# The result of an expert tile computed between the halves of the next tile's first layer

### Which function is being tuned?

```python
logits = jnp.einsum('bsd,de->bse', x, Wg) + bg
topk_vals, topk_idx = jax.lax.top_k(logits, K)          # K = 2 of E = 8
topk_w = jax.nn.softmax(topk_vals, axis=-1)
...
h = jnp.einsum('bsd,edf->bsef', x, W1) + b1             # D = 256, 2*DFF = 1024
a, g = jnp.split(h, 2, axis=-1)
act = jax.nn.silu(a) * g
expert_out = jnp.einsum('bsef,efd->bsed', act, W2) + b2
return jnp.einsum('bse,bsed->bsd', weights_per_expert, expert_out)
```

### What was edited?

On TensorE, ScalarE and VectorE the second layer of tile t - 1 and its scaling are moved from behind tile t's four blocks to between its blocks 1 and 2. TensorE reads the tile's expert number once more per tile. After the last tile's blocks 2 and 3 nothing is left on TensorE but that tile's own `results`. GpSimd's and the DMA queue's streams are unchanged.

```diff
-            def hidden(t, s, e):
-
-                pe.wait_ge(xs_in[s], 16 * ((t - s) // 2 + 1) if isinstance(t, int) else t * 8 + (16 - 8 * s))
-                for m in range(FA):
+            def hidden(t, s, e, blocks=range(FA)):
+
+                if 0 in blocks:
+                    pe.wait_ge(xs_in[s], 16 * ((t - s) // 2 + 1) if isinstance(t, int) else t * 8 + (16 - 8 * s))
+                for m in blocks:
...
-            with pe.Fori(1, (NT - 3) // 2) as j:
-                hidden(2 * j + 1, 1, expert(2 * j + 1))
-                results(2 * j, 0, expert(2 * j))
-                hidden(2 * j + 2, 0, expert(2 * j + 2))
-                results(2 * j + 1, 1, expert(2 * j + 1))
-            t = NT - 3
-            hidden(t + 1, 1, expert(t + 1))
-            results(t, 0, expert(t))
-            hidden(t + 2, 0, expert(t + 2))
-            results(t + 1, 1, expert(t + 1))
-            results(t + 2, 0, expert(t + 2))
+            def pair(t, s):
+
+                e = expert(t)
+                hidden(t, s, e, range(FA // 2))
+                results(t - 1, 1 - s, expert(t - 1))
+                hidden(t, s, expert(t), range(FA // 2, FA))
+
+            pair(1, 1)
+            pair(2, 0)
+            with pe.Fori(1, (NT - 1) // 2) as j:
+                pair(2 * j + 1, 1)
+                pair(2 * j + 2, 0)
+            results(NT - 1, 0, expert(NT - 1))
...
-            def tile(t, s):
+            def tile(t, s, between=False):
                 e = ve.value_load(tabe[0:1, bass.ds(t, 1)], min_val=0, max_val=E - 1)
                 for m in range(FA):
+                    if between and m == FA // 2:
+                        result(t - 1, 1 - s)
                     ve.wait_ge(sil_done, FA * t + m + 1)
...
             with ve.Fori(2, (NT - 1) // 2) as j:
-                tile(2 * j, 0)
-                result(2 * j - 1, 1)
-                tile(2 * j + 1, 1)
-                result(2 * j, 0)
-            tile(NT - 1, 0)
-            result(NT - 2, 1)
+                tile(2 * j, 0, between=True)
+                tile(2 * j + 1, 1, between=True)
+            tile(NT - 1, 0, between=True)
             result(NT - 1, 0)
```

More of the change, by code:

```diff
@@ L1015, in _ @@
             tile(0, 0)
[L1016 to L1021, removed]
-            with sc.Fori(2, (NT - 1) // 2) as j:
-                tile(2 * j, 0)
-                result(2 * j - 1, 1)
-                tile(2 * j + 1, 1)
-                result(2 * j, 0)
-            tile(NT - 1, 0)
-            result(NT - 2, 1)
+            tile(1, 1, between=True)
+            tile(2, 0, between=True)
+            tile(3, 1, between=True)
+            with sc.Fori(2, (NT - 1) // 2) as j:
+                tile(2 * j, 0, between=True)
+                tile(2 * j + 1, 1, between=True)
+            tile(NT - 1, 0, between=True)
             result(NT - 1, 0)
@@ L1379, in _ @@
             tile(0, 0)
[L1380 to L1385, removed]
-            with ve.Fori(2, (NT - 1) // 2) as j:
[L1387 to L1392, removed]
+            tile(1, 1, between=True)
+            tile(2, 0, between=True)
+            tile(3, 1, between=True)
+            with ve.Fori(2, (NT - 1) // 2) as j:
+                tile(2 * j, 0, between=True)
+                tile(2 * j + 1, 1, between=True)
+            tile(NT - 1, 0, between=True)
             result(NT - 1, 0)
```

### What does the profiler show before the change?

The page is one execution under the profiler, slowest core; times in us unless marked ns, Lnnn a source line. Parts: engine busy times, 40 slices in busy tenths (PEclk is TensorE's granted clock), DMA queues, the critical chain, the costliest instruction groups (busy, mean ns, idle before and its releaser), DMA issues. The chain is left out here.

```text
span 950.8 us, 28434 instructions
## 1 busy us (share of the span) xinstructions
PE 853.4 (90%) x6798; PEld 752.8 (79%) x6799; DVE 673.5 (71%) x2358; ACT 556.8 (59%) x1179; POOL 440.2 (46%) x373
## 2 busy tenths in 40 slices
PE   3588799999999851999999999999999999999994
PEld 3466688888888741888888888888888888888883
DVE  4799989988899943666666666666666666666663
ACT  3788788778778640555555555555555555555552
POOL 4112677667666774133434343434333333333334
PEclk8799999999999965999999999999999999999998
DMA  8932544334433325244444444444444445454552
GB/s 292 325 115 100 190 169 155 122 111 172 156 117 117 140 102 179 47 68 67 67 67 67 66 68 66 69 67 68 67 67 67 67 66 68 66 71 65 71 65 34
DMA packets 137967, 98.03 MB, mean 103 GB/s; under 512 B 101136, under 2 KB 123984, under 8 KB 137808
## 3 DMA queue, kind: packets, MB, share of 16 engines
q1 hardware_dynamic: 110928, 61.75, 24.7%
q0 software_dynamic: 26592, 35.67, 21.4%
q10 hardware_dynamic: 416, 0.26, 0.1%
HBM read 32.33 MB, written 46.70 MB: 83 GB/s over the span
## 5 line engine op out<-in xcount | busy, mean ns | idle before, releaser
L600 POOL DMA_INDIRECT out_dram<-ys,tok x142 | 221.2, 1558 | 355.2 <-DVE ys L1377 320.1
L787 PE MATMUL bank<-xsT,w1h 128*128 128x256 f16 x2272 | 342.7, 274 | 16.7 <-DMA xsT<-expert_rows 16.7
L992 ACT ACTIVATE sil<-bank,b1T 128x256 f32<-128x256 f32 x284 | 134.5, 473 | 216.0 <-PE bank L787 182.9
L787 PEld LDWEIGHTS bank<-xsT,w1h 128*128 x2272 | 223.0, 98 | 43.3 <-issue 16.8
L1345 DVE SCALAR_TENSOR_TENSOR act<-bank,b1S,sil 128x256 f32<-128x256 f32 x284 | 137.3, 484 | 147.7 <-ACT sil L992 135.1
L787 PE MATMUL bank<-xsT,w1l 128*128 128x256 f16 x1136 | 217.8, 274 | 0.0
L585 POOL DMA_INDIRECT expert_rows<-xn,slot x128 | 144.8, 1131 | 47.8 <-issue 39.9
L800 PE MATMUL bank<-w2h,ah 128*128 x568 | 154.8, 273 | 0.0
L800 PE MATMUL bank<-w2l,ah 128*128 x568 | 154.8, 273 | 0.0
L800 PE MATMUL bank<-w2h,al 128*128 x568 | 154.8, 273 | 0.0
L709 PE MATMUL bank<-hs,pT 128*128 128x257 f32 x512 | 129.5, 398 | 10.6 <-DVE zb L1210 10.5
(11 more groups left out here) (135 smaller groups left out, 1067.8 us busy)
## 6 DMA issues: line engine op xcount, KB each, us to landing
xt<-in_x_dram SPq DMA_DIRECT2D x16, 512.0 KB, 5.3
xr<-in_x_dram SPq DMA_DIRECT2D x16, 512.0 KB, 3.6
out_dram<-xr SPq DMA_DIRECT2D x16, 512.0 KB
w1h<-in_L_ffn_W_dram SPq DMA_DIRECT2D x7, 512.0 KB, 7.9
w1l<-in_L_ffn_W_dram SPq DMA_DIRECT2D x7, 512.0 KB, 4.2
expert_rows<-pad SPq DMA_DIRECT2D x9, 260.0 KB, 2.8
out_dram<-ys,tok POOLq DMA_INDIRECT x142, 3.8
expert_rows<-xn,slot POOLq DMA_INDIRECT x128
```

Of the source, the lines that this page charges most:

```text
L600: pool.indirect_dma_start(out=acc_d, out_offset=bass.IndirectOffsetOnAxis(ap=tok[s][:, j:j + 1], axis=0), in_=ys[s][:, j, :], in_offset=No ...
L787: i_ = pe.matmul(o, w[:, e * KC + k, f:f + P], xsT[s][:, h * KC + k, :], start=(n_ == 0), stop=(n_ == 3 * KC - 1))
L992: act_(sil[m % 2][:, :], bank[2 + m][:, 0:T], ACT.Silu, bias=b1T[:, bass.ds(e * MT + m, 1)], scale=1.0 / (SX * SW)).then_inc(sil_done, 1)
```

### How long did it take before?

| | before |
|---|---|
| time, median of 3 runs | 952.95 us (951.86 to 954.28) |
| the profiled execution, its own time | 952.55 us |
| its span in the profile | 950.8 us |
| TensorE matmul busy | 853.4 us (90%) |
| VectorE busy | 673.5 us (71%) |
| ScalarE busy | 556.8 us (59%) |
| GpSimd busy | 440.2 us (46%) |

### What was predicted before the run?

The prediction took TensorE's gapless matmuls as the limit of the expert part. From 952.95 us it took 3.3 us off at the end and added about 0.5 us for waits: 950.1 us, between 948.0 and 958.0.

### Faster or slower?

The kernel now needs 2.1% more time.

| | before | after |
|---|---|---|
| time, median | 952.71 us (4 runs) | 973.11 us (971.63 to 974.14, 4 runs) |
| ratio to before | 1 | 1.0212 (95%: 1.0199 to 1.0224) |
| span of the profiled execution | 950.8 us | 971.0 us |
| TensorE's last matmul ends | 937.5 us | 963.5 us |
| from there to the end of the span | 13.3 us | 7.5 us |

A forecast was written before the change was run, and what follows sets the result against it.

The forecast's parts named there:

- the term for the 71 tiles: Expert part's tiles: no gain, and 0 to 3.5 us lost over 70 tiles, entered in the sum as about 0.5 us.
- The change removes no matmul, so inside the tiles there is nothing to win.: Inside the 71 tiles: TensorE is the limit without a gap, 20.00 of 20.00 us matmuls, so no gain there.
- 0 to 0.05 us lost in each tile: Second layer's wait for the tile's last al: margin falls to 0.06 us, costing 0 to 3.5 us, most likely near zero.
- About 3.3 us less: Kernel's end: last but one tile's adds go out earlier, so the last adds land near 947.5 instead of 950.8 us.
- The way to the other side: Al signal outlasts the margin or TensorE restarts late, 0.15 us in 70 tiles, 10.5 us, ending near 960; slower had chance 0.25.

### Why was the prediction wrong?

The forecast was 950.1 us, between 948 and 958 us; the kernel took 973.11 us, against 952.71 us before. The main cause is the third read of the expert number on TensorE, which the change adds in every tile and which the prediction did not count. Put alone into the kernel before, it made it 974.01 us against 953.11 us; taken alone out of the changed kernel, it made that 953.12 us. The step that failed is the term for the 71 tiles. The sum had in it only a late wait for al, 0 to 3.5 us, taken as about 0.5 us, and the third read, which stands in the description of the change, at nothing without a reason. The tiles lost 21.5 us: 18.7 us by the read (8.171 us a tile against 7.900 us without it) and 2.8 us by the wait.

**"The change removes no matmul, so inside the tiles there is nothing to win."** That held for what could be won. TensorE's array worked without a gap before, at one matmul in 0.109 us and 7.860 us a tile, and no kernel tried here was faster in a tile on average.

**What was missing: the pace of TensorE's own instruction stream.** The prediction took an array without gaps for an engine with nothing else near its limit. The stream that feeds it was nearly as busy. From the trace, between its own records and without waiting for the array, it needs about 0.088 us for a matmul of the first layer with its weight load and address computation, 0.047 us for one of the second layer, 0.8 us for a read of the expert number with the register work around it, and 0.4 us for the loop's jump every two tiles. With two reads that is 48 x 0.088 + 24 x 0.047 + 2 x 0.8 + 0.2 = 7.15 us a tile, against 7.86 us of matmuls: hidden. With three it is 7.95 us: no longer hidden. This sum is an estimate from single stretches of the trace. Measured were 8.17 us a tile; part of the rest is that the reads themselves took longer, 0.35 us on average in the changed kernel and 0.37 us with the third read in the old order, against 0.33 us in the kernel before and 0.30 us in the changed kernel without the third read. Why they lengthen wasn't tried.

The jump is the other half of it. In the changed kernel only the tiles with the jump on the way to their second layer were long, 8.45 us, the others took 7.91 us. With the loop written out over four tiles, so that it jumps back 15 times instead of 33, the kernel took 961.99 us, and the tiles without a jump 7.90 to 7.95 us. Neither the read alone nor the jump alone empties the array in the new order; together they do.

The Trainium skill, Advanced Engine Details and Errata, section Engine Queue Depths, gives TensorE a queue of 64 instructions. The traces show how far its stream was ahead when it could be: a read of the kernel before began 1.8 us before the array came to the block behind it, about 17 matmuls and 17 weight loads, so that no more than about half of such a queue is seen in use here.

**"0 to 0.05 us lost in each tile" at the wait for al.** The prediction held that al ends 2.56 us behind the tile's last block and is needed 2.62 us behind it, which leaves 0.06 us for the signal from VectorE to TensorE. The kind and the range were right: a tile of the changed kernel without the third read takes 7.900 us, 0.04 us more than before, 2.8 us in 69 tiles. I had taken it for most likely near zero; it was near the upper bound. The working behind it was not right, and that the size came out is partly luck. Three lines of the timeline of that kernel show it; the weight load behind the tile's last block had started at 606.13:

```profile
608.20 0.42 DVE L1364 SCALAR_TENSOR_TENSOR al<-act,ah 128x256 f16<-128x256 f32 x1 [0.15 <-ACT ah L1005]
...
608.88 0.10 PEld L801 LDWEIGHTS bank<-w2h,ah 128*128 128x128 f16 x1
608.89 0.28 PE L801 MATMUL bank<-w2h,ah 128*128 x1
```

The signal takes 0.25 us and not 0.06 us, while al ends a little sooner, 2.49 us behind the block. So the weight load comes 0.13 us after 608.75, where it was due. But before, this weight load started 0.11 us ahead of its matmul (601.87 and 601.98), and here it starts 0.01 us ahead, so the matmul itself comes only 0.03 us after 608.86, where it was due.

**"About 3.3 us less" at the end of the kernel.** The mechanism was right: from TensorE's last matmul to the end of the span it was 13.3 us before and 7.5 us after, as the adds of the last but one tile are now issued before TensorE ends, and TensorE waited 2.4 us for the last al. The timeline of the kernel after shows that wait, and the end of the adds:

```profile
958.43 0.42 DVE L1364 SCALAR_TENSOR_TENSOR al<-act,ah 128x256 f16<-128x256 f32 x1
...
959.02 0.35 PE L801 MATMUL bank<-w2h,ah 128*128 x1 [2.38 <-DVE al L1364]
...
963.78 1.55 POOL L600 DMA_INDIRECT out_dram<-ys,tok  x1 [4.64 <-DVE ys L1374]
...
965.64 1.55 POOL L600 DMA_INDIRECT out_dram<-ys,tok  x1 [0.31 <-issue]
```

The size was 5.8 us less behind TensorE's end and about 2.6 us more ahead of the last second layer (from weight load to weight load), but also 1.7 us more because in the profiled execution the last 24 matmuls ran partly at a lower clock, which leaves about 1.5 us. In the changed kernel without the third read those matmuls kept the full pace (2.80 us from the first weight load to the end of the last matmul, against 4.47 us), and the end gave about 2.7 us. There the gain at the end and the loss at the wait nearly cancel: 953.12 us against 953.11 us.

**The way to the other side was named with the wrong cause.** I had written that the signal might outlast the margin, or TensorE restart late after every wait, 0.15 us in each of 70 tiles, 10.5 us. TensorE does start late, but for the most part not because of the wait: in the tiles behind a jump the al had been done for 0.6 to 1.05 us when the second layer started. And it came to 0.31 us a tile.

### What carries over to other kernels?

An engine that shows no gap may be fed by an instruction stream with little to spare. Before work is split or put in another order, add up what the stream itself has to do between two waits: reads of registers from memory, register arithmetic, jumps, and each instruction's issue. The page of the profile leaves these out of the busy time, but the view of one line shows them, and "issue" as what ended an idle time is their mark. It is not a sure one: with the third read in the old order 4.5 us of the same idle time stood under another engine, whose signal had not been waited for.

When a refactoring calls a helper once more, as here for a value that a register still held, ask for that call's price in the innermost loop: one more register read in a tile, about 0.8 us of the stream, lengthened the tile by 0.31 us, 4% of it, while reordering 24 matmuls cost 0.04 us. And vary the two separately, the order without the read and the read without the order, before judging the order.

### What did the runs show of the hardware?

A read of a number from memory into a register of TensorE's stream takes 0.30 us at the least and up to 0.74 us, and at least 0.64 us pass from its start to that of the stream's next step behind it. This is the line that does it in the changed kernel over the whole span (count, then ns: least, median, most):

```profile
L807 PEldq FUSED_REGOPS  x280: 42/151/165, 366.7 to 955.5; - x140
L807 PEldq TENSOR_LOAD <-tabe x212: 296/306/740, 366.1 to 955.2; - x106
L807 PEldq SEQ_ASSERT  x212: 18/18/23, 366.9 to 955.7; - x106
```

It is 212 reads there and 142 before. The compare-and-branch at the end of the loop's body took 0.215 us when it jumped back, with 0.40 us from its start to that of the read behind it, and 0.083 us the one time that it left the loop:

```profile
L822 PEldq COMPARE_BRANCH  x34: 83/215/231, 415.4 to 955.0; - x34
```
The Trainium skill, Advanced Engine Details and Errata, section Control Flow Timing, has about 0.108 us for a compare-and-branch; the trace shows twice as much where it jumps back, and the measurement decides.

Ahead of the loop and behind it, where the wait for al compares with a constant, the second layer starts 0.15 us after the end of al; inside the loop, where it compares with a register, 0.25 us. The other steps of the stream may differ there too, so the comparison isn't shown to be the reason.

At the end of the changed kernel, after 2.4 us in which TensorE stood still, the granted clock was 0.62 from 959 to 963.5 us (columns: length of the stretch; busy us and instructions of PE, PEld, DVE, ACT and POOL; granted clock; DMA share; GB/s), between its levels of 1.2 GHz and 2.4 GHz, so part of that stretch ran at the lower one:

```profile
956.00:959.00 3.00, 0.64 (x6) 0.32 (x4) 2.20 (x8) 1.50 (x5) 2.69 (x2) 1.00 0.37 40
959.00:963.50 4.50, 4.46 (x24) 3.14 (x24) 1.18 (x7) 0.47 (x1) 0.14 (x1) 0.62 0.28 31
```

After the same pause the changed kernel without the third read did its last 24 matmuls at full pace, with a granted clock of 1.00 from 940.4 to 943.2 us. Each is one profiled execution, and what makes the difference stays open.
